# The scan of a decoder layer: the block's first step multiplies the state in its PSUM bank, and the read-outs' sums are dealt out two j to a step

**Profiler page.** How to read it: one execution, slowest core, us unless ns; L and a number is a source line. 1 busy time by engine, 2 the same in 40 slices (tenths; PEclk the granted TensorE clock), 3 DMA queues, 4 the chain that set the end, 5 groups by cost and what they waited for, 6 DMA issues and landing times. The chain is left out here.

```text
span 3391.0 us, 56459 instructions
## 1 busy us (share of the span) xinstructions
PE 3044.8 (90%) x16590; PEld 1689.9 (50%) x16591; DVE 2327.4 (69%) x4582; ACT 976.8 (29%) x2134; POOL 1949.1 (57%) x1967
## 2 busy tenths in 40 slices
PE   7999968999999999999949999999959999999992
PEld 6777742333333333333326666666636666666661
DVE  5888868888888888888739999999833222222326
ACT  5777740000000000000026556665621111111111
POOL 4555559888888888898724555555522222222220
PEclk9999989999999999999969999999969999999996
DMA  3555551121112112111142333333222222332326
GB/s 113 173 173 170 167 166 47 50 71 49 49 53 74 49 49 66 54 49 49 35 122 69 115 114 105 107 96 100 94 89 45 45 45 45 45 46 44 46 45 206
DMA packets 287091, 282.68 MB, mean 83 GB/s; under 512 B 73536, under 2 KB 260416, under 8 KB 282944
## 3 DMA queue, kind: packets, MB, share of 16 engines
q1 hardware_dynamic: 239552, 222.13, 21.9%
q0 software_dynamic: 25728, 34.75, 6.0%
q10 hardware_dynamic: 21760, 25.17, 2.2%
HBM read 153.64 MB, written 128.33 MB: 83 GB/s over the span
## 5 line engine op out<-in xcount | busy, mean ns | idle before, releaser
L863 PE MATMUL sc_state<-sc_z,nident 64*64 64x512 f32 x2040 | 546.9, 604 | 90.9 <-POOL sc_z L807 72.4
L807 POOL TENSOR_TENSOR sc_z<-sc_u,sc_coef 128x512 f32<-128x512 f32 x510 | 538.0, 1055 | 128.3 <-DVE sc_u L848 128.3
L863 PE MATMUL sc_state<-sc_x,ident 64*64 64x512 f32 x2048 | 553.3, 610 | 30.2 <-POOL sc_x L786 20.9
L1810 POOL DMA_INDIRECT x_d<-e_y,e_to x136 | 212.0, 1559 | 598.7 <-ACT e_y L1791 577.0
L786 POOL TENSOR_TENSOR sc_x<-sc_kv 128x512 f32<-128x512 f32 x512 | 540.0, 1055 | 13.0 <-DMA sc_kv<-kv_d 13.0
L863 PE MATMUL sc_o_p<-sc_r_prod,ident 64*64 64x512 f32 x2048 | 524.8, 589 | 0.8 <-issue 0.8
L841 DVE TENSOR_TENSOR sc_prod<-sc_state,sc_coef 128x512 f32<-128x512 f32 x510 | 352.2, 691 | 212.1 <-PE sc_state L863 197.5
L1825 DVE COPY e_h_t<-e_ht_p 128x512 f32<-128x512 f32 x136 | 94.1, 692 | 418.3 <-PE e_ht_p L1756 418.3
L863 PEld LDWEIGHTS sc_state<-sc_z,nident 64*64 64x64 f32 x2040 | 124.6, 131 | 488.1 <-issue 487.5
L933 ACT COPY sc_o<-sc_o_p 128x256 f32<-128x256 f32 x64 | 20.7, 375 | 1203.5 <-PE sc_o_p L863 1203.5
L825 DVE TENSOR_TENSOR sc_r_prod<-sc_state,sc_coef 128x512 f32<-128x512 f32 x512 | 348.8, 681 | 1.7 <-PE sc_state L863 1.7
(11 more groups left out here) (245 smaller groups left out, 5361.0 us busy)
## 6 DMA issues: line engine op xcount, KB each, us to landing
coef_d<-coef SPq DMA_DIRECT2D x64, 512.0 KB, 3.5
sc_coef<-coef_d SPq DMA_DIRECT2D x32, 1024.0 KB, 5.1
e_x<-xs_d SPq DMA_DIRECT2D x136, 128.0 KB, 2.0
kv_d<-coef SPq DMA_DIRECT2D x64, 256.0 KB, 4.3
sc_kv<-kv_d SPq DMA_DIRECT2D x64, 256.0 KB, 5.9
bg_in<-bg_d SPq DMA_DIRECT2D x32, 512.0 KB, 3.8
m_send_row<-x_d SPq DMA_DIRECT2D x64, 256.0 KB, 3.0
x_in<-in_x_dram SPq DMA_DIRECT2D x32, 256.0 KB, 4.1
```

The lines of the kernel that those rows point to most:

```text
L807: pool.tensor_tensor(wide(z[:, h]), by_i(u[:, :, h]), by_j(coef[:, slot(r, B_)]), ALU.mult).then_inc(z_ok[h], 1)
L863: last = pe.matmul(dst[to * HP:(to + 1) * HP], weights[rows, row * HP:(row + 1) * HP], src[rows], start=start, stop=stop, skip_group_check ...
L1810: pool.indirect_dma_start(x2_d, bass.IndirectOffsetOnAxis(to[:, m, 0:1], 0), y[:, s], None, compute_op=ALU.add).then_inc(added, 16)
```

**Starting point.**

| | us |
|---|---|
| median of 3 runs | 3392.93 (3389.73 to 3396.79) |
| the profiled execution's time | 3392.78 |
| its span | 3391.0 |
| TensorE matmuls busy | 3044.8 (90%) |
| VectorE busy | 2327.4 (69%) |
| GpSimd busy | 1949.1 (57%) |
| scan: VectorE's first and last product with a | 498.3 to 1680.9 |

**Computes.**

```python
def step(S, xs):                      # S: batch x heads x 16 x 16
    r_t, w_t, k_t, v_t, a_t, b_t = xs
    sa = jnp.einsum('bhij,bhj->bhi', S, a_t)
    S = S * jnp.exp(w_t)[:, :, None, :] + sa[..., None] * b_t[:, :, None, :] + v_t[..., None] * k_t[:, :, None, :]
    o_t = jnp.einsum('bhij,bhj->bhi', S, r_t)
    return (S, o_t)
```

**Change tried.** In a block's first step VectorE writes the decayed state over the state in its bank, as the last of its operations for that half, in place of writing it to a tile of SBUF that TensorE then brings back. TensorE's addition of x waits for that product alone. The sums of the read-outs, which left out k = 0 and took two or three j in each of the half steps of k = 5, 6, come as one j after each of the two x additions in all eight steps; j = 14 and 15 fall in k = 0 of the block that follows.

```diff
-        kept = sb("sc_kept", [P, 2, W])
...
                                 read((r - 1) % RING, h).then_inc(prod_ok[h], 1)
-                                if k == 0:
-                                    dve.tensor_tensor(wide(kept[:, h]), wide(state[h][:]), by_j(coef[:, slot(r, W_)]),
-                                                      ALU.mult).then_inc(kept_ok[h], 1)
                                 dve.wait_ge(a_ok[h], t)
                                 dve.tensor_reduce(u[:, :, h], prod[:, h].rearrange("p (h i j) -> p h i j", h=HQ, j=D),
                                                   AX.X, ALU.add).then_inc(u_ok[h], 1)
+                                if k == 0:
+                                    dve.wait_ge(prod_ok[h], t)
+                                    dve.tensor_tensor(wide(state[h][:]), wide(state[h][:]), by_j(coef[:, slot(r, W_)]),
+                                                      ALU.mult).then_inc(kept_ok[h], 1)
...
-                PART = [[]] + [[range(j, j + 1), range(j + 1, j + 2)] for j in range(0, 8, 2)] + [
-                    [range(8, 10), range(10, 11)], [range(11, 13), range(13, 14)], [range(14, 15), range(15, 16)]]
+                PART = [[range(j, j + 1), range(j + 1, j + 2)] for j in (14, 0, 2, 4, 6, 8, 10, 12)]
...
                     if k == 0:
                         pe.wait_ge(kept_ok[h], at(pe, i * 2 + s))
-                        pe.sem_inc(passed, 1)
-                        quarters(state[h], kept[:, h], ident, False, True).then_inc(kept_in[h], 1)
-                        pe.wait_ge(kept_in[h], at(pe, i * 2 + s))
                     pe.wait_ge(x_ok[h], t)
...
-                            sums = PART[k] if not (first and s == 0) else []
+                            sums = PART[k] if not (first and (s == 0 or k == 0)) else []
+                            summed = s if k == 0 else 1 - s
                             if not (first and r == 1):
                                 add_z(1, at(pe, i * RING + r - 1))
                             add_x(0, t, i, s, k)
                             if sums:
-                                sum_r(1 - s, sums[0])
+                                sum_r(summed, sums[0])
                             add_z(0, t)
                             add_x(1, t, i, s, k)
                             if sums:
-                                sum_r(1 - s, sums[1])
+                                sum_r(summed, sums[1])
 
                 pairs(pe, steps)
                 add_z(1, T - 1)
+                sum_r(0, range(14, D))
```

More of the change, by code:

```diff
@@ L718, in scan @@
         ld, stored = both("ld"), both("stored")
-        a_ok, prod_ok, u_ok, kept_ok, kept_in, z_ok, x0_ok, x_ok, x_in, s_ok = (
-            both(n) for n in "a prod u kept kept_in z x0 x x_in s".split())
+        a_ok, prod_ok, u_ok, kept_ok, z_ok, x0_ok, x_ok, x_in, s_ok = (
+            both(n) for n in "a prod u kept z x0 x x_in s".split())
         prep_ok, o_m, o_ok, passed = sem("c_prep"), sem("c_o_m"), sem("c_o"), sem("c_passed")
```

**Estimate beforehand.** No engine alone bounds the scan, but a ring of VectorE, GpSimd and TensorE, about 4.27 us a step; 0.6 us at the block's start and 0.4 from the sums make 1.0 us in 31 blocks: 3362 us, between 3345 and 3388.

**Outcome.** The edit saved 0.82% of the run time.

The changed kernel takes 3363.80 us, median of 4 runs (3361.97 to 3366.47), against 3391.33 us (3388.44 to 3396.79) of the kernel before beside it: 27.5 us less, a ratio of 0.9918 with a 95% interval of 0.99 to 0.9935.

The account below looks back on a forecast made before the run.

Parts of the forecast that it names:

- the even sums: At k = 5 and 6, half steps with two j (1.91 us of sums ahead of z) go: 0.4 us for the two.
- The shorter way: At k = 0, the second half's x starts at about 5.0 us, not 6.52; its next product comes 0.67 us earlier.
- the first half's wait: At k = 1 VectorE waits for the sum of j = 15; the first half starts at about 6.3 us, 0.75 later.
- The other side: At k = 0, sum not overlapping x, slower PSUM product: block loses up to 0.9 us, 3420 us; chance of slower 0.10.

**Why the prediction was right, and where its reasons fell short.**

**The main cause.** The kernel became faster by 27.5 us, 3391.33 to 3363.80, because TensorE no longer brings the decayed state back: at a block's first step (k = 0) it had to add the kept state, x and z to a half's bank one behind the other, each waiting for the one before. With the product written into the bank, behind the sum into u as in the change, and the sums of the read-outs as before, the kernel took 3350.40 us, 46.1 less than the kernel before beside it, and a block 35.69 us in place of 37.23. VectorE's new order, the sum into u ahead of the product, has little part in that gain: alone it made the kernel 17.4 us slower, and with the product in the bank but the old order the gain was still 43.4 us, at 35.94 us a block.

**The other half of the change costs time.** The sums dealt out two j to a step, in the kernel with the matmul, took 20.8 us more than before (3417.26); added to the product in the bank they lengthen a block from 35.69 to 36.37 us. So the product in the bank gives about as much with either order of the sums, 46.1 us or 20.8 + 27.5 = 48.3. Two things lie in what the change's sums cost. The last sum, j = 15, now stands behind the second half's x at k = 0, and VectorE must wait for it before k = 1, since it overwrites the products there; the profile shows that wait 30 times, 40.7 us in all. With the two sums of k = 0 moved ahead of and behind the first half's x, nothing else, the wait was gone, a block took 35.36 us and the kernel 3339.40, 57.1 less than before. So the wait costs 1.01 us a block (35.36 to 36.37), and the even sums by themselves give 0.33 (35.69 to 35.36). Together: 1.54 for the product in the bank, and 0.33, less 1.01, are the 0.86 us by which the change shortens a block.

**The time.** I forecast 31 us less, 3362 us, within 3345 to 3388; measured were 27.5 us less, 3363.80. The sum was 1.0 us a block in 31 blocks; measured were 0.86 a block.

**Where the starts would lie.** I forecast that after the block's start the second half's x comes at about 5.0 us, the first half's next product at about 6.3 and the second's at about 8.15. Measured were 4.97, 6.23 and 8.03. That the sum of j = 15 would run beside x held: they start 0.02 us apart (1004.09 and 1004.11). The x goes through the tiles of the array that lead from one half of the partitions to the other, the sum through the other two. The Trainium skill, TensorEngine Tiling (Array Packing), section Tiling Modes, says that different tiles can carry out weight loads and matmuls in parallel; these rows agree.

**The shorter way and the wait, in one term.** The prediction set the second half's shorter way against the first half's wait, held that the second half was the later one, and counted 0.6 us a block for both together. Measured were 1.54 us for the way and 1.01 for the wait, 0.53 left: the size was nearly right. The reason was only half right. The second half was the later one in the kernel before, but with the wait it no longer sets the pace: in the changed kernel the first half's products follow, from 6.23 us after the block's start up to k = 5, at one ring of 4.28 us each (one round of VectorE, GpSimd and TensorE), and the second half, 0.79 us earlier than before at k = 1, is only 0.55 us earlier at k = 3. That it had started k = 1 0.12 us sooner than forecast made up for half of what it then lost, so the nearness of the 0.6 is in part luck. Nor was the wait free for the second half, whose product VectorE takes right behind the first half's: without the wait it started k = 1 at 7.27 us in place of 8.03, and k = 5 at 24.37 in place of 25.37. The prediction measured the wait against the kernel before (0.75 us later) and not against the change without it, and so did not see that the change gives away 1.0 us a block.

**The even sums.** The kernel before sums three j in each of the steps k = 5 and 6, two behind the first half's x and one behind the second's. Dealing them out evenly was put at 0.4 us for the two steps and gave 0.33, measured between two kernels without the wait. Between the kernel before and the changed one the first half's two steps shrink by 0.53 (9.29 to 8.76 us), but there the distance of the halves differs too, so that figure is not the even sums' alone. Both terms were a little too large, and the total came out close because each of them was close.

**The other side.** The way to a slower kernel was that the sum doesn't overlap x and that the product into PSUM is slow. Neither happened. VectorE's product took 689 ns into the bank and 682 ns into SBUF. The Trainium skill, VectorE: DVE Perf Modes, section The perf-mode tier table, puts float32 tensor_tensor in the same 1x mode with SBUF and with PSUM operands. Both products here read the state from PSUM, so their durations fit that table, but no run shows one with SBUF operands alone.

**What to carry to other kernels.**

Where an accumulator in PSUM has to be rescaled, look at what must follow it in order: a product in place takes the way through SBUF and back, and its wait, out of the chain for the same number of VectorE operations. When work is spread more evenly over steps, see which semaphore its last piece sets and who waits for it; a piece that moves into an idle slot can carry a buffer's release behind the step's latest input. And when a change brings a new wait into one of two interleaved rings, price it against the same change without the wait, in both rings: set against the kernel before, the wait here looked like 0.68 us in the ring that had time to spare, and it cost 1.0 us a block.

**What the runs showed that I had not expected.**

Where VectorE waits for the operation right ahead of it, the two start 0.72 us apart and not 0.60 or 0.61, about 0.11 us more (the product in the bank with the old order), while the same wait one operation later cost nothing that shows: in the changed kernel the product in the bank starts 0.59 us after the sum ahead of it (1000.33 and 1000.92). A product into the bank right behind a read of that bank was not run without the wait, so that the wait alone makes the difference is likely and not shown.
